# A 7x7 depthwise convolution on TensorE: six column phases of 21 rows in place of four of 32, and the element-wise work around it moved

### What is the reference?

```python
x = x + _L0_conv_ref(_gn(x), ...)   # box sums at four scales, logarithms, a slope per pixel
x = x + _L1_conv_ref(_gn(x), ...)   # relu(inverse of mixed low modes + x @ W.T + b)
x = x + _L2_conv_ref(_gn(x), L2_conv_W, L2_conv_b)
x = x + _L3_conv_ref(_gn(x), ...)   # DCT and rfft, 64x64 modes mixed over channels, inverse

def _L2_conv_ref(x, W, b):          # LENGTH = 7, SIGMA = 1.5
    C = x.shape[-1]
    y = lax.conv_general_dilated(x, W, window_strides=(1, 1), padding='SAME',
            dimension_numbers=('NHWC', 'HWIO', 'NHWC'), feature_group_count=C)
    return jax.nn.relu(y + b) * SIGMA ** 2
```

### Which lines change?

- Six phases (of 38, 38, 37, 37, 37, 37 columns, kept as 38) by 21 rows (15 and a border of 3 on each side) lie in the partitions, three phases in each half; 15 blocks lie along the free dimension. x2 and x3 have this layout, so the pass before stores 12 pieces of a sample in place of 8, and the pass after works on 228 columns in place of 224.
- A channel's convolution is two matmuls, each cut in two for the PSUM banks (304 and 266 columns). The phases of the upper half are put out one place off, which the addition undoes. The bias comes in through a spare partition.
- ScalarE normalises (three activations a channel); VectorE takes relu and addition in one operation straight from PSUM, in four pieces (two halves of the partitions, two banks), and normalises one edge column.
- The product with 2.25 goes into the factors of the normalisation.
- In `pass_spectral` VectorE writes groups of up to six columns, and the statistics take two operations in place of one, for 37 columns and for the rest.

```diff
-NP = 4
-NY = W // NP
-NB = 9
-RB = 26
+NP = 6
+NY = -(-W // NP)
+FULL = W // NP
+TAIL = W % NP
+NB = 15
+RB = 15
 PADR = 3
+HR = RB + 2 * PADR
...
+    def first_of(ph):
+        return (P // 2) * (ph // 3) + HR * (ph % 3)
...
-        blocks = bass.AP(d["x2"].tensor, 0, [[sample2, B], [C * NY, NP], [row, 32], [RB * row, NB], [1, C * NY]])
+        blocks = bass.AP(d["x2"].tensor, 0, [[sample2, B], [C * NY, NP], [row, HR], [RB * row, NB], [1, C * NY]])
...
                 for ph in range(NP):
-                    sp.dma_start(X2[32 * ph:32 * ph + 32, cg % 4].rearrange("r b c y -> r b (c y)"),
+                    sp.dma_start(X2[first_of(ph):first_of(ph) + HR, cg % 4].rearrange("r b c y -> r b (c y)"),
                                  blocks[e, ph, :, :, cg * CG * NY:(cg + 1) * CG * NY]).then_inc(x2in[cg % 4], 16)
...
-                    rows = slice(32 * ph + PADR, 32 * ph + PADR + RB)
+                    rows = slice(first_of(ph) + PADR, first_of(ph) + PADR + RB)
                     sp.dma_start(d["x3"][e, :, cg, ph].rearrange("(b r) c y -> r b (c y)", r=RB),
                                  X3[rows, cg % 2].rearrange("r b c y -> r b (c y)")).then_inc(x3out[cg % 2], 16)
...
-                after(pe, sem["relu_ready"], e * C + (c - 1))
-                for s in range(3):
-                    last = pe.matmul(PS[:, c % 2, 0:NW], Bd[:, c * 3 + s, :], N2[:, c % 4, :, s:s + NY],
-                                     start=(s == 0), stop=(s == 2))
+                pe.wait_ge(sem["rim_ready"], e * C + (c + 1))
+                after(pe, sem["x3_ready"], e * C + (c - 1))
+                for s in range(2):
+                    for k, (b0, b1) in enumerate(BANK):
+                        last = pe.matmul(PS[:, 2 * (c % 2) + k, 0:(b1 - b0) * NY], Bd[:, c * 2 + s, :],
+                                         N2[:, c % 4, b0:b1, s:s + NY], start=(s == 0), stop=(s == 1))
...
+            def norm(e, c):
...
+                for v, b0, b1 in ((1, 0, 1), (2, NB - 1, NB), (0, 1, NB - 1)):
+                    last = act.activation(N2[:, c % 4, b0:b1, 1:1 + FULL], X2[:, cg % 4, b0:b1, k, 0:FULL], ACT.Identity,
+                                          scale=cf[:, v, 0, c:c + 1], bias=cf[:, v, 1, c:c + 1])
+                last.then_inc(sem["n2_ready"], 1)
...
+            def norm_rim(e, c):
...
+                dve.scalar_tensor_tensor(out=N2[:, c % 4, :, 1 + FULL], in0=X2[:, cg % 4, :, k, FULL],
+                                         scalar=cf[:, 0, 0, c:c + 1], in1=rim[:, c, :], op0=ALU.mult,
+                                         op1=ALU.add).then_inc(sem["rim_ready"], 1)
+
+            def add(e, c):
...
+                dve.wait_ge(sem["conv_ready"], e * C + (c + 1))
+                for h, rows in enumerate(HALVES):
+                    for bank, (b0, b1) in enumerate(BANK):
+                        conv = PS[rows, 2 * (c % 2) + bank, 0:(b1 - b0) * NY].rearrange("p (b y) -> p b y", y=NY)
+                        last = dve.scalar_tensor_tensor(out=X3[rows, cg % 2, b0:b1, k, 0:NY - h], in0=conv[:, :, h:],
+                                                        scalar=0.0, in1=X2[rows, cg % 4, b0:b1, k, 0:NY - h],
+                                                        op0=ALU.max, op1=ALU.add)
+                last.then_inc(sem["x3_ready"], 1)
...
+                dve.bn_stats(st.bn[:, t, g, :], mine[:, :, :, 0:FULL])
+                return dve.bn_stats(st.bn[:, T + t, g, :], mine[:, 0:TAIL, :, FULL])
```

More of the change, by code:

```diff
@@ L52 @@
 LEVEL = {2: 0, 4: 1, 8: 2}
+SIGMA2 = 2.25
 class Steps:
@@ L94, in __init__ @@
     def __init__(self, sb, name, segments, count, ahead=False, rows=P):
-        self.segments, self.count, self.nrows = segments, count, rows
+        counts = count if isinstance(count, tuple) else (count,)
+        self.segments, self.counts, self.nrows = segments, counts, rows
         self.bn = sb(name + "_bn", [rows, segments, G, 6])
@@ L133, in dve_deviations @@
         steps.settle()
[L134 to L137, removed]
+        each = self.segments // len(self.counts)
+        for k, count in enumerate(self.counts):
+            of = slice(k * each, k * each + each)
+            pairs = self.dev[:, of].rearrange("p s g k -> p (s g) k")
+            last = dve.scalar_tensor_tensor(out=pairs, in0=self.bn[:, of].rearrange("p s g v -> p (s g) v")[:, :, 2:6:3],
+                                            scalar=1.0 / count, in1=pairs, op0=ALU.mult, op1=ALU.add)
+        last.then_inc(sem, 1)
     def pe_variance(self, pe, st, once, tile_of, sem):
@@ L1134, in body @@
                     for h in range(2):
-                        q = p + PAIRS * h
-                        for ph in range(NP):
+                        y0 = HALF * h + 16 * p
+                        for y in range(y0 // NP, (y0 + 15) // NP + 1):
+                            first, end = max(y0, NP * y), min(y0 + 16, NP * y + NP)
+                            cols = slice((first - y0) * C, (end - y0) * C)
                             last = dve.scalar_tensor_tensor(
[L1138 to L1141, removed]
+                                out=XO[:, par, t, first - NP * y:end - NP * y, :, y].rearrange("p k c -> p (k c)"),
+                                in0=PS[:, 2 + 2 * (n % 2) + h, cols], scalar=0.0, in1=XC[:, n % RING, h, cols],
                                 op0=ALU.max, op1=ALU.add)
@@ L1171, in pass_conv @@
     R = H // 2
-    NW = NB * NY
+    BANK = ((0, 8), (8, NB))
+    SPARE = P // 2 - 1
+    HALVES = (slice(0, P // 2), slice(P // 2, P))
+    def first_of(ph):
+        return (P // 2) * (ph // 3) + HR * (ph % 3)
     with Scope(nc, "d_") as z:
-        Bd = z.sb("Bd", [P, C * 3, P])
+        Bd = z.sb("Bd", [P, C * 2, P])
         X2 = z.sb("X2", [P, 4, NB, CG, NY])
-        N2 = z.sb("N2", [P, 4, NB, NY + 2])
-        Rl = z.sb("R", [P, 2, NW])
+        N2 = z.sb("N2", [P, 4, NB, NY + 1])
         X3 = z.sb("X3", [P, 2, NB, CG, NY])
         XR = z.sb("XR", [R, 2, T, NP, CG, NY])
-        XP = z.sb("XP", [R, 2, CG, T, NP, NY])
+        XP = z.sb("XP", [R, 2, CG, T, W])
         Zs = z.sb("Zs", [HALF, 2, P * C])
@@ L1185, in pass_conv @@
         rowstat = z.sb("rowstat", [R, 1, P])
-        inside = z.sb("inside", [P, 2])
-        b2 = z.sb("b2", [P, C])
+        inside = z.sb("inside", [P, 4 + NB])
+        ab = z.sb("ab", [P, 2, C])
         cf = z.sb("cf", [P, 3, 2, C])
+        rim = z.sb("rim", [P, C, NB])
         half = z.sb("half", [P, G])
@@ L1250, in _ @@
                 sp.dma_start(dst[:], src).then_inc(sem["const_in"], 16)
-            sp.dma_start(b2[:], d["b2"].rearrange("(a c) -> a c", a=1).to_broadcast([P, C])).then_inc(sem["const_in"], 16)
+            for p in (SPARE, P - 1):
+                sp.dma_start(X2[p:p + 1].rearrange("p k b c y -> p (k b c y)"), d["nil"]).then_inc(sem["const_in"], 16)
             load(0, 0)
@@ L1288, in over_rows @@
                         for t in range(T):
-                            last = pe.matmul(PS[0:HALF, 2 + 2 * (cg % 2) + yc, k * P:k * P + P],
-                                             XP[:, cg % 2, k, t, 2 * yc:2 * yc + 2, :].rearrange("p k y -> p (k y)"),
+                            last = pe.matmul(PS[0:HALF, 4 + yc, k * P:k * P + P],
+                                             XP[:, cg % 2, k, t, HALF * yc:HALF * yc + HALF],
                                              Fr[:, t, :], start=(t == 0), stop=(t == T - 1))
@@ L1363, in keep_modes @@
                 act.dma_start(d["spec3"][e, :, quarter * 512:quarter * 512 + 512], SO[:, k, :]).then_inc(mst[k], 16)
+            def norm(e, c):
+                cg, k = divmod(c, CG)
+                if c == 0:
+                    after(act, sem["cf_ready"], e + 1)
+                if k == 0:
+                    act.wait_ge(x2in[cg % 4], e * (32 * NP) + 16 * NP * (cg // 4 + 1))
+                after(act, sem["conv_ready"], e * C + (c - 3))
+                for v, b0, b1 in ((1, 0, 1), (2, NB - 1, NB), (0, 1, NB - 1)):
+                    last = act.activation(N2[:, c % 4, b0:b1, 1:1 + FULL], X2[:, cg % 4, b0:b1, k, 0:FULL], ACT.Identity,
+                                          scale=cf[:, v, 0, c:c + 1], bias=cf[:, v, 1, c:c + 1])
+                last.then_inc(sem["n2_ready"], 1)
             def body(e, prev, more):
                 for c in range(C):
+                    if e is not None:
+                        if c + 2 < C:
+                            norm(e, c + 2)
+                        elif more:
+                            norm(e + 1, c + 2 - C)
                     if prev is not None:
@@ L1380, in body @@
                             keep_modes(prev, c - 29)
[L1381 to L1385, removed]
                 if prev is not None:
                     keep_modes(prev, 3)
-            act.wait_ge(sem["setup"], 2)
+            act.wait_ge(sem["setup"], 1)
+            act.wait_ge(sem["const_in"], NCONST * 16)
+            norm(0, 0)
+            norm(0, 1)
             turns(act, body)
@@ L1405, in factors @@
```

(72 more changed lines are left out.)

57 lines of the change are left out of this document (31 added, 26 removed).

### What does the profiler show before the change?

One profiled execution on the slowest core, in us unless ns is written; L12 is line 12 of the kernel. 1 busy time (PEld: TensorE's weight loads), 2 busy tenths in 40 slices (PEclk: granted clock), 3 DMA queues, 4 the chain that ended last, 5 costly groups with the idle time before them and its releaser, 6 DMA issues. The chain is left out here.

```text
span 7549.4 us, 110163 instructions
## 1 busy us (share of the span) xinstructions
PE 6634.7 (88%) x36704; PEld 4279.4 (57%) x36704; DVE 5403.9 (72%) x10761; ACT 4031.2 (53%) x6054; POOL 326.8 (4%) x274
## 2 busy tenths in 40 slices
PE   5999999999999999589999979999999999635998
PEld 2555555555555555467777736666666666523444
DVE  8999999999999998547667755555555555266666
ACT  4998889898989899522222214343444434101221
POOL 0000000000000000010000000000000000000111
PEclk9999999999999999889999989999999999667999
DMA  2222222222222221466666677676767666399999
GB/s 84 75 75 75 75 75 75 75 75 75 75 75 75 75 75 36 154 186 215 195 194 215 214 198 178 165 183 163 181 163 185 169 174 161 115 326 274 359 358 336
DMA packets 664672, 1176.91 MB, mean 156 GB/s; under 512 B 201842, under 2 KB 511586, under 8 KB 651202
## 3 DMA queue, kind: packets, MB, share of 16 engines
q1 hardware_dynamic: 597442, 916.81, 39.5%
q10 hardware_dynamic: 47104, 140.54, 6.8%
q0 software_dynamic: 19712, 114.31, 3.8%
HBM read 706.59 MB, written 464.91 MB: 155 GB/s over the span
## 5 line engine op out<-in xcount | busy, mean ns | idle before, releaser
L454 PE MATMUL a_PS<-a_H,a_band 128*128 128x448 f32 x5120 | 2124.6, 570 | 269.3 <-DVE a_H L556 184.8
L454 PEld LDWEIGHTS a_PS<-a_H,a_band 128*128 128x128 f32 x5120 | 992.7, 200 | 1244.2 <-issue 1024.5
L1279 PE MATMUL d_PS<-d_N,d_Bd 128*128 128x504 f32 x3072 | 1370.5, 598 | 69.2 <-ACT d_R L1384 46.2
L369 ACT ACTIVATE a_L<-a_PS,a_eps 128x896 f32<-128x896 f32 x1024 | 1024.7, 1001 | 297.6 <-PE a_PS L454 297.1
L1279 PEld LDWEIGHTS d_PS<-d_N,d_Bd 128*128 128x128 f32 x3072 | 574.8, 193 | 721.4 <-issue 716.7
L1460 DVE TENSOR_TENSOR d_X<-d_R,d_X 128x504 f32<-128x504 f32 x512 | 347.9, 680 | 861.6 <-ACT d_R L1384 861.6
L378 ACT ACTIVATE a_X<-a_L,a_alp 128x224 f32<-128x224 f32 x1024 | 820.5, 802 | 16.5 <-DVE a_L L565 16.5
L1384 ACT ACTIVATE d_R<-d_PS,d_b 128x504 f32<-128x504 f32 x512 | 347.3, 681 | 763.9 <-PE d_PS L1279 670.6
L1137 DVE SCALAR_TENSOR_TENSOR c_XO<-c_PS,c_XC 128x128 f32<-128x128 f32 x1792 | 471.0, 408 | 319.9 <-PE c_PS L1009 319.9
L563 DVE TENSOR_TENSOR a_L<-a_L 128x1792 f32<-128x1792 f32 x256 | 517.3, 2021 | 183.3 <-ACT a_L L369 183.3
L1590 DVE TENSOR_TENSOR e_OUT<-e_PS,e_X 112x224 f32<-112x224 f32 x1024 | 417.4, 539 | 222.2 <-PE e_PS L1544 184.5
(11 more groups left out here) (185 smaller groups left out, 7982.5 us busy)
## 6 DMA issues: line engine op xcount, KB each, us to landing
d_X<-tmp_x SPq DMA_DIRECT2D x512, 252.0 KB, 5.1
a_X<-in_x SPq DMA_DIRECT2D x32, 3584.0 KB, 11.6
c_XC<-tmp_x SPq DMA_DIRECT2D x224, 512.0 KB, 4.8
tmp_x<-d_X SPq DMA_DIRECT2D x512, 204.8 KB
tmp_x<-a_X SPq DMA_DIRECT2D x32, 3136.0 KB, 11.6
tmp_x<-c_XO SPq DMA_DIRECT2D x128, 784.0 KB, 6.9
d_XR<-tmp_x ACTq DMA_DIRECT2D x256, 392.0 KB, 5.0
e_X<-tmp_x SPq DMA_DIRECT2D x128, 784.0 KB, 15.2
```

The source lines that it names most:

```text
L369: act.activation(out, PS[:, b0:b0 + 2, 0:2 * W], ACT.Ln, bias=eps[:, 0:1]).then_inc(sem["ln_done"], 1)
L454: last = pe.matmul(PS[:, 2 * (j % 2) + k, 0:2 * W], band[:, pos, :], Hb[:, u % 2, level, y1:y1 + HALF, :].rearrange("p y c -> p (y c)"), s ...
L1279: last = pe.matmul(PS[:, c % 2, 0:NW], Bd[:, c * 3 + s, :], N2[:, c % 4, :, s:s + NY], start=(s == 0), stop=(s == 2))
```

### How fast was the old version?

| | us |
|---|---|
| median of 3 runs (7542.49 to 24241.59) | 7545.31 |
| the profiled execution's own time | 7550.94 |
| its span | 7549.4 |
| PE busy in the span | 6634.7 (88%) |
| DVE busy | 5403.9 (72%) |
| ACT busy | 4031.2 (53%) |
| matmuls of the convolution, L1279, all 3072 | 1370.5 |
| relu, L1384, all 512 | 347.3 |
| addition, L1460, all 512 | 347.9 |
| normalisation, L1417, all 1536 | 482.2 |

### What did the forecast say?

The prediction took DMA on the seven engines carrying the convolution's loads as the bound: 130 us plus 28 for ScalarE's queue, 158 us a sample, 28 more than now, 16 times about +450 us, giving 7980 us, range 7700 to 8350.

### Did it help?

Change in run time: +3.8%.

The kernel after takes 7826.88 us (median of 4 runs, 7819.86 to 7836.86); the kernel before, run beside it, 7545.4 us. The ratio is 1.0375, with a 95% interval of 1.0355 to 1.0396: 3.75% slower, some 281 us. The ratio leaves out one run of the kernel before, which took 24241.59 us.

What follows compares the result with a forecast made beforehand.

Steps and rivals of the forecast that it cites:

- Loads of 21 rows use seven engines: Convolution loads: engines are the largest divisor of the row count up to 16, so 21 rows use 7, stores 15.
- A 608 B packet takes about 45 ns: SyncE's queue in the convolution: 608 B packets lie between 39.5 and 55 ns (55 at 849 B before); 45 taken.
- the forecast's own sum: Convolution DMA per sample: 2160 load and 720 store packets per engine, 130 us, plus 28 for ScalarE's queue, 158 us.
- That sum is the limit, since the seven engines are full: Convolution stage: DMA on seven engines sets 158 us a sample, 28 more than now, 16 times: about +450 us.
- TensorE would need some 109 us a sample: Convolution stage: matmul falls from 85.6 to about 64.5 us a sample, so TensorE would need some 109 us of 130.
- 7220 us would do if the loads spread evenly over 16 engines: Strongest opposing case, convolution loads: DMA needs some 103 us, TensorE's 109 hold; faster by over 2% had chance 0.20.
- the 336 us (16 x 21) hoped for from fewer columns: Convolution stage in the opposing case: 21 us off each of 16 samples, TensorE's 109 us against 130 before.
- The other stages gain or lose some 10 us: Stages outside the convolution: together they gain or lose some 10 us.

### Why was the prediction right, and where it was off?

The direction and the range were right (7827 in 7700 to 8350), the point was 153 us too high, and the picture behind the point was partly wrong: it had no term for the order in which loads and stores stand in one queue.

The main cause: after the change VectorE, which now takes the convolution straight from PSUM into the output tile, waits 147 us of every 1000 for the store of that tile, 21 us of the 144 that a sample takes, and TensorE waits for VectorE's banks. The stores stand in SyncE's queue behind the loads of the next channels, and these drain slowly, as 15120 packets a sample on seven of the 16 DMA engines. With the stores put ahead of the loads in the same queue, and nothing else changed, the kernel took 7664.8 us in place of 7826.9; with the loads on ten engines as well (and one border row in 21 not loaded), 7568.5; with the stores on GpSimd's queue, 7530.8 against 7545.1 before the change, and the wait was gone.

- **Loads of 21 rows use seven engines.** Right. The count of packets under 512 B in 1000 us is 9422; seven engines a load give 9449, sixteen would give 12419.
- **A 608 B packet takes about 45 ns.** Slightly high: 40.5 ns in the mean of SyncE's queue. With that, the forecast's own sum, for the 2880 packets of a sample's loads and stores on each of the seven engines, is 2880 x 40.5 = 117 us, and with the 27 of ScalarE's queue 144 a sample, which is what the stage took.
- **That sum is the limit, since the seven engines are full.** This step failed, although its number fits. A packet's time was not fixed: with loads over ten engines it was 46.0 ns, with each load issued as 16 and 5 rows 54.5, and with the rows three partitions apart 35.7. Spreading the loads over more engines brought 92 us in the first case and cost 91 in the second. And with the stores first, the same packets at 40.8 ns passed in 134 us a sample (2137 us of stage), less than the 144 at which the engines were taken to be full. The times of packets also overlap on an engine: in one stretch of 5.6 us of the kernel after, the mean share of all 16 engines is 1.04. So their sum is no bound, and that it came to 144 is in part luck. What set the pace was a loop: additions done, six loads issued, six stores issued behind them, stores landed, one of two output buffers free again. The loads' slow drain counts in that loop, and its place in the order counts as much.
- **TensorE would need some 109 us a sample, and 7220 us would do if the loads spread evenly over 16 engines.** Near as busy time, too low as a time. With one row in 21 loaded the stage still took 123 us a sample and the kernel 7499.2 us. TensorE's busy time was 1773 us in the stage, 111 a sample; but 190 us of idle time came with it, where it had 49 before. Its longest waits there are 99.8 us for VectorE's addition and 50.7 for ScalarE's normalisation; before the change it waited 46.2 us for ScalarE's relu. So of the 336 us (16 x 21) hoped for from fewer columns, 71 could be had here even with loads for next to nothing.
- **The other stages gain or lose some 10 us.** Right: the stage accounts for 265 of 272 us.

What stays open: how much of the gain on GpSimd's queue is its separate place and how much its larger packets, 2140 B in the mean in place of some 600; and how much of a packet's time hangs on the partitions that it goes to. A third output buffer was not tried.

### What carries over to other kernels?

Before a tile's row count is changed for the array's sake, look at what it does to the DMAs: here 32 rows to 21 meant 16 engines to seven, and 896 B packets to 608. Read a DMA queue as a sequence: a store that frees a buffer belongs ahead of the prefetches in its queue, or in another queue (162 and 296 us here, with no change to the computation). And a sum of busy time that happens to equal the period does not show that the engine is the limit; move the order of the work and see whether the sum still binds.

### What did the runs show of the hardware that was not expected?

- With more engines on the same few partitions each DMA packet was slower: in SyncE's queue, nearly all of 608 B, a packet took 40.5 ns with loads on seven engines, 46.0 on ten, 54.5 when 16 engines wrote 16 neighbouring partitions. With the same split and the rows three partitions apart it took 40.2, but there the issues were slower too.
- Where a store is queued mattered more here (162 and 296 us) than how many engines the loads use (92 us from seven to ten, with one row in 21 not loaded). The Trainium skill, "DMA: Bandwidth & Descriptors", section "Issuing engines are not separate DMA queues", says that issuing from several engines saves only the sequencer's time, usually little; here the stores' move to GpSimd's queue took 3.8% off the kernel (7826.9 to 7530.8 us), partly perhaps by their larger packets.
- An issue's length in SyncE's queue is mostly waiting: for loads of 21 rows 281 ns at the shortest, 973 in the median, 3945 at the longest. But its least length changes with the rows it names: with the same 21 rows three partitions apart it was 772 ns, and for a single row 797.
- A stall is paid twice on TensorE. In one stall of 6.29 us, in which it waited for VectorE, the clock was granted at 0.70 in the mean over the idle stretch and 0.72 over the matmuls behind it, between its levels of 1.2 and 2.4 GHz, and they took 5.60 us for 16 records, where the eight just before the stall, at 1.00, took 2.09 (windows of the kernel after; columns as above):

```profile
5490.00:5495.60 5.60, 5.60 (x42) 4.84 (x40) 2.34 (x5) 3.25 (x6) 0.00 (x0) 1.00 1.04 221
5495.60:5501.90 6.30, 0.05 (x1) 0.00 (x0) 1.70 (x5) 4.45 (x11) 0.00 (x0) 0.70 0.58 156
5501.90:5507.50 5.60, 5.56 (x18) 4.21 (x19) 3.85 (x11) 1.41 (x3) 0.00 (x0) 0.72 0.66 147
```

  Over the stage the mean fell from 0.98 to 0.88, so part of the smaller number of columns was lost again to a slower clock.
